# A graph layer with an LSTM and edge attention: scores ahead of values in the last iteration, and two small norm instructions moved from VectorE to GpSimd

## The diff under test

The job lists of all five engines are new. In iterations 0 to 2 VectorE ends a statistic with the aggregation; GpSimd adds epsilon to the variance and multiplies the mean by -1, two more instructions beside its power and product. In the last iteration the scores no longer wait for the values: the log row (`LG`) and the half of the scores of the first two batches (`SD`) go ahead of the other half (`SC`), and the values (`V`) behind it. The node sums are split by half of the edges (`OE`, then `O`), so that the first half waits for one half of the messages; the fourth group of nodes lies in two banks. The last group's norm and store are split between VectorE and ScalarE, and VectorE takes the third group whole. The idle matmuls ahead of `AB` go from 14 to 18.

```diff
 PE_ORDER = """
...
-    L430@4035 OX0@6 GM0@1720 NP1@4 GM1 NP0@3 OX1@5 OX2@4 GM2 GX3 GX2 GX0 GX1 Q1@3 Q0@0 V1@2 V0@1 SC@7 OX3@3 AB0@0
-    AB1@2 MW0@1 MW1@7 O2 O0 O1 O3
...
+    N0@0 L401@273 L400@456 N2@1 N1@2 L411@7034 L410@5607 L421@3415 L420@6043 L431@1750 GM0@2364 L430@1570 NP1@5 GM1
+    NP0@1 OX2@7 GM2 OX0@0 OX1@5 GX2 GX1 GX0 GX3 Q0@1 Q1@6 LG@3 SD SC V0@2 OX3@41 V1@6 AB1@2 AB0@3 MW0@6 MW1@2 OE1 O1
+    OE0 O0 OE2 O2 OE3 O3
...
 ACT_ORDER = """
...
-    XH2 HP1 HP0 GX2 GX0 Q1 Q0 V1 V0 SC MW0 MW1 F2 F0 F1
...
+    TC430 HP1 HP0 GX2 GX0 Q0 Q1 V0 SC V1 MW0 MW1 F1 F0 F3
...
 DVE_ORDER = """
...
-    R420 S420 D420 N2 ST2 C431 C430 S431 NP1 S430 TP1 NP0 TP0 AP1 AP0 LP1 LP0 GX3 GX1 Q1 Q0 SCA SCB AB0 AB1 MW0 MW1
-    VT2 VT0 VT1 VT3 F3
...
+    C430 NP1 S430 TP1 NP0 TP0 AP1 AP0 LP1 LP0 GX1 GX3 Q0 Q1 SCA SCB AB1 AB0 MW0 MW1 VT1 VT0 VT2 VT3 F2 F3
...
-WARM_LAST = 14
+WARM_LAST = 18
...
                     pool.wait_ge(S[made], N[made][at, i])
-                    r = rstd[:, k, :]
+                    r, to = rstd[:, k, :], shift[:, int(kind == "RT"), k, :]
+                    if i < ITERS - 1:
+                        pool.tensor_tensor(r, mv[:, :, k, 1], eps_c[:, 0:1].broadcast_to([128, G]), ALU.add)\
+                            .then_inc(S["variance"], 1)
+                        pool.wait_ge(S["variance"], N["variance"][kind, at, i])
                     pool.tensor_tensor(r, r, half_c[:, 0:1].broadcast_to([128, G]), ALU.pow).then_inc(S[done], 1)
                     if ("A" if kind == "RS" else "F", at, i) not in ACTS:
                         continue
+                    if i < ITERS - 1:
+                        pool.tensor_tensor(to, mv[:, :, k, 0], minus_c[:, 0:1].broadcast_to([128, G]), ALU.mult)\
+                            .then_inc(S["negated" + last[-1]], 1)
+                        pool.wait_ge(S["negated" + last[-1]], N[last][at, i])
                     pool.wait_ge(S[done], N[done][at, i])
-                    to = shift[:, int(kind == "RT"), k, :]
                     pool.tensor_tensor(to, to, r, ALU.mult).then_inc(S[last], 1)
...
                 for b in range(G):
                     ins = dve.bn_aggr(mv[:, b, k, :], stats[:, b, k, :])
+                if i < last:
+                    ins.then_inc(S[done], 1)
+                    return
                 link(ins)
-                TS(shift[:, n, k, :], mv[:, :, k, 0], -1.0, None, ALU.mult)
+                if ("F" if n else "A", str(k), i) in ACTS:
+                    TS(shift[:, n, k, :], mv[:, :, k, 0], -1.0, None, ALU.mult)
                 TS(rstd[:, k, :], mv[:, :, k, 1], EPS, None, ALU.add).then_inc(S[done], 1)
...
+                for b in range(2 if k == 3 else G):
+                    ins = TS(res[:, b, k, :], out_sum(k, i, b), mv[:, b, k, 0:1], rstd[:, k, b:b + 1],
                              ALU.subtract, ALU.mult)
...
+            def scores_of(to, k, start, stop):
+
+                for b in (2 * k, 2 * k + 1):
+                    ins = mm(to[0:16, 0:E], a_blk[:, b, :], qe[:, k, (b % 2) * E:(b % 2 + 1) * E],
+                             start=(start and b == 2 * k), stop=(stop and b == 2 * k + 1))
+                return ins
+
+            def to_nodes(job, ec, start, stop):
+
+                c = int(job[1])
+                for to, cols in out_parts(c) if job[2] == last else [(bank(job), slice(0, G * D))]:
+                    for hl in (HI, LO):
+                        ins = mm(to, sel_s[:, ec, c * 128:(c + 1) * 128], mw[:, hl, ec, cols],
+                                 start=(start and hl == HI), stop=(stop and hl == LO))
                 return ins
...
                 elif kind == "SC":
                     if i == last:
-                        pe.wait_ge(S["log_done"], 1)
-                        mm(bank(job)[0:16, 0:E], ident[0:16, 0:16], log_b[:, :], start=True, stop=False)
+                        pe.wait_ge(S["lrelu_ready"], N["lrelu_ready"]["1", i])
+                        scores_of(bank(("LG", "", i)), 1, False, True).then_inc(S["sc_full"], 1)
+                        continue
...
+                elif kind == "OE":
+                    pe.wait_ge(S["mw_ready"], N["mw_ready"]["0", i])
+                    to_nodes(job, 0, False, False)
                 elif kind == "O":
-                    c = int(at)
+                    if i == last:
+                        pe.wait_ge(S["mw_ready"], N["mw_ready"]["1", i])
+                        to_nodes(job, 1, False, True).then_inc(S["out_full"], 1)
+                        continue
```

More of the change, by code:

```diff
@@ L83 @@
[L83 to L92, removed]
@@ L93 @@
[L93 to L96 removed]
+    U0@0 W@12 U1@3 Z0@4 U2@5 Z1@6 Y0@7 U3@0 Y1@1 Z2@2 H0@3 Y2@4 H1@6 1: U0@7 0: Z3@5 H2@2 1: U1@1 Z0@0 0: Y3@3 P@4
+    1: U2@7 Z1@5 0: H3@2 E@61 L100@347 L101@205 L102@372 1: Y0@4 0: L103@016 L200@527 1: Z2@1 U3@0 Y1@3 2: U0@6 0:
@@ new lines @@
+    L201@752 1: Z3@0 0: L210@7215 1: Y2@6 0: LN@7 L211@2154 L301@371 2: Z0@2 1: Y3@6 2: U1@5 0: L300@403 L311@7216
+    2: Z1@0 0: L310@3425 2: U3@1 0: L321@6704 L320@5321 L400@670 2: U2@4 0: N2@5 L401@321 N1@6 L410@7052 N0@1
+    L411@3670 L420@5216 L421@3705 L430@2167 L431@3501 1: H0@4 H2@7 0: N3@5 1: H1@3 H3@6 2: Y1@2 Y0@0 1: L100@147 2:
+    Z3@5 1: L101@361 2: Z2@2 1: L102@473 2: Y3@6 1: L200@547 3: U1@0 1: L103@315 0: GX3@4 GX1@2 GX2@7 1: L201@036
+    L210@1450 0: GX0@6 1: L211@7314 0: Q0@0 Q1@5 3: Z1@2 1: L301@367 0: SC@1 3: U3@4 U0@0 0: V0@5 1: L300@673
@@ new lines @@
+    L311@2145 0: AB0@3 V1@7 AB1@6 2: Y2@2 1: L321@1457 L310@6105 0: MW1@3 MW0@4 1: L400@726 L320@1053 0: O0@7 1:
+    L401@264 0: O3@0 O1@1 O2@5 1: L410@3764 L411@2135 3: Z0@7 U2@6 1: L420@4123 N0@5 L421@0614 L430@2530 N2@6 N1@1
+    L431@4725 2: H0@3 1: N3@6 2: H1@0 H2@4 H3@7 3: Y0@2 Z2@5 2: L100@160 L102@347 L101@126 L103@034 3: Y1@7 2:
+    L200@120 1: GX0@6 3: Z3@3 2: L201@421 1: GX1@0 3: Y3@3 1: GX3@4 GX2@2 2: L210@7614 L211@7615 L301@402 1: Q0@6
+    Q1@7 3: Y2@1 2: L300@540 1: SC@2 2: L311@7654 1: V0@0 V1@6 2: L310@7253 1: AB1@2 AB0@5 2: L321@0463 1: MW1@7
@@ new lines @@
+    MW0@1 2: L320@5426 1: O2@0 2: L401@371 L400@452 1: O1@6 O0@0 O3@7 2: L410@1345 L411@2603 L420@4512 N2@6
+    L421@0375 L430@4120 N1@6 L431@3715 N0@0 3: H2@4 2: N3@2 3: H0@6 H3@3 H1@7 L102@150 L100@246 L101@371 L103@502
+    L201@463 2: GX3@7 GX2@5 GX1@1 GX0@0 3: L200@645 2: Q1@7 Q0@2 V1@0 V0@6 SC@1 3: L210@4572 L211@3061 2: AB0@2
+    AB1@7 MW0@5 MW1@4 3: L301@361 2: O0@2 3: L300@705 2: O1@4 O3@3 O2@6 3: L311@1207 L310@4561 L321@2073 L320@5461
+    N0@0 L401@273 L400@456 N2@1 N1@2 L411@7034 L410@5607 L421@3415 L420@6043 L431@1750 GM0@2364 L430@1570 NP1@5 GM1
@@ L127 @@
-    TC401 TC400 2: F0 3: i411 g411 f411 o411 TC411 2: F1 3: i410 g410 f410 o410 2: F2 3: i421 g421 o421 TC410 f421
-    2: F3 3: g420 i420 f420 TC421 o420 A0 TC420 i431 g431 f431 XH0 o431 A1 g430 i430 XH1 f430 TC431 A2 o430 TC430
-    XH2 HP1 HP0 GX2 GX0 Q1 Q0 V1 V0 SC MW0 MW1 F2 F0 F1
+    X0 CA0 CA1 CA2 CA3 X1 W U0 X2 U1 X3 Z0 U2 1: X0 0: Y0 Z1 LW Y1 Z2 H0 U3 1: X1 0: H1 Y2 1: U0 X2 0: Z3 H2 1: U1
+    X3 0: Y3 2: X0 1: U2 0: H3 1: Z0 Z1 0: i100 o100 i101 g100 g101 o101 TC100 o102 R100 g102 g103 i103 i102 TC103
@@ new lines @@
+    TC102 TC101 o103 R101 R103 o200 i200 1: U3 0: g200 R102 TC200 2: X2 0: R200 2: U0 0: i201 o201 1: Z2 0: g201 2:
+    X1 0: TC201 i210 R201 g210 f210 1: Y0 Y1 0: o210 TC210 LN R210 g211 1: Y2 0: i211 f211 o211 1: Z3 0: i301 g301
+    TC211 2: Z0 0: R211 o301 TC301 1: Y3 0: R301 g300 o300 2: U1 0: i300 2: X3 0: g311 TC300 f311 R300 o311 i311 2:
+    Z1 0: TC311 g310 o310 i310 f310 R311 TC310 2: U3 0: R310 i321 g321 f321 o321 TC321 R321 i320 g320 f320 o320 i400
+    g400 TC320 TC400 o400 R320 2: U2 0: g401 o401 i401 3: X1 0: TC401 i410 g410 f410 o410 TC410 g411 i411 f411 o411
@@ new lines @@
+    TC411 i420 g420 f420 o420 3: X0 0: g421 TC420 i421 o421 f421 g430 TC421 o430 A1 g431 i431 f430 i430 f431 o431 A0
+    TC430 TC431 1: H0 0: A2 1: H2 H1 H3 0: A3 2: Y1 1: i100 g100 o100 TC100 i101 R100 g101 2: Z3 1: i102 2: Y0 1:
+    g102 o102 o101 TC102 TC101 R102 i200 g200 R101 2: Z2 1: TC200 3: U1 2: Y3 1: o200 i103 0: GX3 1: g103 o103 R200
+    i201 TC103 0: GX2 1: o201 g201 R103 i210 TC201 g210 R201 o210 0: GX0 1: f210 0: GX1 3: X3 1: g211 TC210 i211
+    f211 R210 0: Q0 1: o211 0: Q1 1: g301 o301 i301 TC211 TC301 3: Z1 1: R301 R211 3: U3 0: SC 3: U0 0: V0 1: o300
@@ new lines @@
+    g300 i300 i311 g311 f311 o311 TC311 0: V1 1: TC300 R311 R300 i321 f321 g321 2: Y2 1: o321 TC321 i310 g310 f310
+    R321 o310 TC310 0: MW1 1: R310 i400 0: MW0 1: g400 o400 TC400 g320 i320 f320 o320 TC320 g401 R320 3: X2 1: o401
+    i401 TC401 i410 0: F0 1: g410 f410 o410 g411 i411 f411 o411 TC410 0: F2 1: TC411 0: F1 3: U2 1: g420 i420 f420
+    0: F3 1: TC420 o420 i421 g421 f421 o421 TC421 3: Z0 1: i430 g430 f430 o430 i431 g431 TC430 f431 o431 TC431 A2 A0
+    A1 A3 2: H1 H2 H0 H3 3: Y0 2: i100 g100 o100 i102 TC100 g102 o102 R100 i101 TC102 g101 i103 o101 TC101 g103 R102
@@ new lines @@
```

(137 more changed lines are left out.)

78 lines of the change are left out of this document (10 added, 68 removed).

## The program it belongs to

```python
def reference(x, adj, ...):          # x [16, 512, 128], adj [512, 512]
    h = relu(adj @ (x @ Wg0 + bg0))  # per batch, over nodes
    h = relu(adj @ (h @ Wg1 + bg1))
    for p in 1..4:                   # windows of p nodes; the last node takes the LSTM's last state
        wins = h[:, :nw * p].reshape(B * nw, p, H)
        h[:, idx_p] = lstm_last(Wih[p-1], Whh[p-1], bih[p-1], bhh[p-1], wins)
    x = layernorm(x + h)
    # edge attention, 4 heads, 256 edges (src, dst)
    e = a . leaky_relu(Xq[src] + Xq[dst]) + log(adj[src, dst])
    attn = segment_softmax(e, src)
    Y = segment_sum(attn * Xv[dst], src) @ W_out.T
    return layernorm(x + Y)          # both norms without gain, eps 1e-5
```

## The kernel as it stood

| | before |
|---|---|
| median of 3 runs | 484.51 us (482.5 to 485.33) |
| the profiled execution | 482.21 us, span 480.4 us |
| TensorE busy | 450.4 us, 94% |
| VectorE busy | 379.1 us, 79% |
| ScalarE busy | 356.4 us, 74% |
| GpSimd busy | 95.1 us, 20% |
| chain that ended last | TensorE 58%, VectorE 22%, ScalarE 10%, issue 5%, GpSimd 2%, DMA 2% |

### One profiled run, no edit

How to read it: one execution, slowest core, us unless ns; L and a number is a source line. 1 busy time by engine, 2 the same in 40 slices (tenths; PEclk the granted TensorE clock), 3 DMA queues, 4 the chain that set the end, 5 groups by cost and what they waited for, 6 DMA issues and landing times.

```text
span 480.4 us, 7616 instructions
## 1 busy us (share of the span) xinstructions
PE 450.4 (94%) x2520; PEld 385.8 (80%) x2520; DVE 379.1 (79%) x972; ACT 356.4 (74%) x732; POOL 95.1 (20%) x111
## 2 busy tenths in 40 slices
PE   8999999999999999999999999899989989888952
PEld 7878788899988878999988779889867779877541
DVE  2575798578976888798985999999948888998555
ACT  5373977876667896889778989588779886886403
POOL 3260025011314111022034000031430000326003
PEclk9999999999999999999999999999999999999978
DMA  7800000300012200004013000023140000140002
GB/s 224 297 33 34 3 30 16 111 22 24 24 44 67 65 3 1 1 23 132 23 49 110 18 1 1 1 66 111 46 132 1 1 1 1 49 127 2 0 0 87
DMA packets 29530, 23.77 MB, mean 49 GB/s; under 512 B 2562, under 2 KB 25604, under 8 KB 29236
## 3 DMA queue, kind: packets, MB, share of 16 engines
q1 hardware_dynamic: 28340, 20.15, 13.3%
q0 software_dynamic: 1152, 3.15, 2.2%
HBM read 15.95 MB, written 7.34 MB: 48 GB/s over the span
## 4 chain that ended last, share of the span: by engine, by line
PE 58%; DVE 22%; ACT 10%; issue 5%; POOL 2%; DMA 2%; POOLq 0%; SPq 0%; DVEq 0%; ACTq 0%
PE ps L1053 11%; PE ps L1055 10%; PE ps L1054 10%; PE ps L1109 5%; PE ps L1106 5%; PE ps L1105 5%; ACT gates L592 4%; DVE stats L867 2%; PE ps L1200 2%; PE ps L1282 2%; PE ps L1264 2%; DMA x_in<-x 2%; PE ps L1137 1%; PE ps L1298 1%; ACT res L600 1%
## 5 line engine op out<-in xcount | busy, mean ns | idle before, releaser
L592 ACT ACTIVATE gates<-ps,lbias 128x256 f32<-128x256 f32 (+3 forms) x312 | 160.5, 568 | 22.5 <-PE ps L1109 17.2
L1053 PE MATMUL ps<-h_t,wl_s 128*128 128x256 f32 (+3 forms) x240 | 81.3, 339 | 2.2 <-DVE h_t L928 1.4
L545 POOL TENSOR_TENSOR rstd<-rstd,half_c 128x4 f32<-128x4 f32 x31 | 33.5, 1079 | 247.3 <-DVE rstd L873 247.3
L1054 PE MATMUL ps<-h_t,wl_s 128*128 128x256 f32 (+3 forms) x240 | 78.7, 328 | 0.0
L1055 PE MATMUL ps<-h_t,wl_s 128*128 128x256 f32 (+3 forms) x240 | 78.7, 328 | 0.0
L670 ACT ACTIVATE gates<-cell 128x512 f32<-128x512 f32 (+2 forms) x88 | 45.6, 521 | 21.4 <-DVE cell L821 18.3
L1105 PE MATMUL ps<-rec,wl_s 128*128 128x256 f32 (+3 forms) x192 | 58.6, 312 | 2.3 <-DVE rec L838 1.2
L1106 PE MATMUL ps<-rec,wl_s 128*128 128x256 f32 (+3 forms) x192 | 58.3, 310 | 0.0
L1109 PE MATMUL ps<-rec,wl_s 128*128 128x256 f32 (+3 forms) x192 | 52.8, 315 | 3.9 <-DVE rec L859 3.8
L1053 PEld LDWEIGHTS ps<-h_t,wl_s 128*128 128x128 f32 x240 | 45.2, 189 | 8.1 <-DVE h_t L928 1.9
L600 ACT ACTIVATE res<-res,shift,rstd 128x128 f32<-128x128 f32 x108 | 44.4, 485 | 5.6 <-POOL shift L550 5.4
(11 more groups left out here) (192 smaller groups left out, 1025.4 us busy)
## 6 DMA issues: line engine op xcount, KB each, us to landing
x_in<-x SPq DMA_DIRECT2D x16, 256.0 KB, 3.4
res<-x SPq DMA_DIRECT2D x16, 256.0 KB, 3.0
out<-res SPq DMA_DIRECT2D x16, 256.0 KB, 2.5
rows_d<-res SPq DMA_DIRECT2D x12, 256.0 KB, 2.6
res<-adjT SPq DMA_DIRECT2D x4, 256.0 KB, 5.7
gates<-w_ih SPq DMA_DIRECT2D x1, 1024.0 KB, 7.3
gates<-w_hh SPq DMA_DIRECT2D x1, 1024.0 KB, 9.7
res<-consts SPq DMA_DIRECT2D x1, 449.0 KB, 7.2
```

What stands on the lines that cost most here:

```text
L545: pool.tensor_tensor(r, r, half_c[:, 0:1].broadcast_to([128, G]), ALU.pow).then_inc(S[done], 1)
L592: act.activation(gates[:, s, g, 0:w], gate_bank(p, t, k, i, g)[:, 0:w], ACT.Tanh if g == GG else ACT.Sigmoid, bias=lbias[:, 0, p - 1, g:g ...
L1053: mm(o, l[HI], r[HI], start=start, stop=False)
L1054: mm(o, l[HI], r[LO], start=False, stop=False)
```

## A guess before measuring

The prediction took TensorE to bound the body and the tail to be one chain. It took 1.8 us for the tail and 1.0 us for the body off 484.5 us, giving 481.7 us, range 478.3 to 485.6.

## Measured

The edit saved 0.52% of the run time.

The changed kernel takes 481.71 us (median of 20 runs, 479.89 to 484.43) against 484.8 us for the kernel before (20 runs, 482.45 to 488.29): ratio 0.9948, 95% interval 0.9930 to 0.9967.

The account below looks back on a forecast made before the run.

Parts of the forecast that it names:

- Body: Iterations before the tail: 1.0 us gain, out of 6.9 us of TensorE idle time in the stretch shown.
- VectorE's relief: Iterations 0 to 2: 24 statistics drop two small VectorE instructions, 24 x 0.34 = 8.2 us of VectorE work.
- Scores ahead of values: Tail: second half of the scores ends 1.7 us earlier; after ScalarE's table load, 0.7 us remain.
- the trap: Tail: ScalarE's 1.28 us table load, hidden before, now follows a value copy that waits for the scores.
- Node sums split by halves of the edges: Tail: only half of the first four matmuls (1.00 us) waits for the second half of the input, gaining 0.5 us.
- Last norm split between VectorE and ScalarE: End of the tail: 1.37 us by VectorE alone, now split with ScalarE, gaining 0.6 us.
- the other side: Recurrent steps: the new order of four engines adds some 5 us of TensorE waits, 487.5 us; chance of slower 0.12.

## Looking back

### Why the time was foretold and its reasons were not

The forecast was 481.7 us and the kernel took 481.71 us. That was luck: the forecast added 1.0 us in the body, and in the tail 0.7 us for earlier scores, 0.5 us for split node sums and 0.6 us for a split last norm. Some 2 us of this did not come, and a term that the forecast lacked, TensorE's clock in the tail, was about as large.

**Main cause.** The gain lies in the tail, and most of it is TensorE's granted clock there. With everything of the change but the new tail (new order, epsilon and negated mean on GpSimd, old tail) the kernel took 484.27 us, ratio 1.0007 (0.9984 to 1.0029), where the whole change has 0.9948 (0.9930 to 0.9967). With the whole change but 14 idle matmuls in place of 18 ahead of the spread of the attention weights it took 483.38 us, ratio 0.9987 (0.9970 to 1.0003): four idle matmuls that compute nothing for the output carry 0.39% of the 0.52%, or 1.9 us (0.14% to 0.64%, estimated from the two intervals).

The reason is in the traces. With 14 idle matmuls the messages ran at 1.2 GHz in all four kernels that were traced (the kernel before; epsilon and negated mean moved alone; everything but the new tail; the whole change with 14); with 18 they ran at full clock in two of three (the new tail on the old lists, without and with epsilon and negated mean on GpSimd), but not in the profiled execution of the whole change. So the four matmuls do not hold the clock in every execution. When the clock falls to 1.2 GHz before the messages (in the kernel before 0.4 us ahead of the spread of the weights, in the others at its end or behind it), the 16 message matmuls take 3.75 us instead of 2.02, and from the first message to the first statistics of the last norm 6.42 us pass instead of 4.22. The whole new tail lasts 36.28 us at full clock and 38.81 at the lower one; the old tail, at the lower clock, 39.1 to 39.9.

The spans agree: the shortest of the changed kernel is 477.8 us and with 14 idle matmuls 480.4 us, 2.6 us apart, as the same tail at two clocks is (38.81 - 36.28 = 2.53); 10 of 20 executions of the changed kernel had a mean clock of 0.993 or more, with 14 idle matmuls none of 12 more than 0.987. The forecast copied "14 to 18" into the description and gave it no term.

**Body: 1.0 us forecast, nothing measured.** The step took a share of TensorE's 6.9 us of idle time between 350 and 430 us for VectorE's relief and the new order. With epsilon and negated mean moved alone the kernel took 484.27 us, ratio 1.0002 (0.9974 to 1.0031). This took 5.0 us of busy time from VectorE between 20 and 440 us, not the 8.2 us that the forecast added up from the durations: in the kernel before the second instruction starts 0.08 us after the first, so that a pair holds VectorE for about 0.24 us and not for 0.34 (24 pairs: 5.8 us, an estimate).

```profile
124.28 0.17 DVE L872 TENSOR_SCALAR shift<-mv 128x4 f32<-128x4 f32 x1
124.36 0.16 DVE L873 TENSOR_SCALAR rstd<-mv 128x4 f32<-128x4 f32 x1
```

TensorE stood idle as long as before, 14.1 against 13.5 us of 420. The instructions were real, 0.18 and 0.16 us each, but TensorE's waits did not hang on them; GpSimd does the same in 0.284 and 0.269 us. The new order with it gave nothing either: the ratio without the new tail is 1.0007, and its interval (from 0.9984) shuts out a gain of 1.0 us, or 0.21%.

**Scores ahead of values: 0.7 us forecast, none measured.** The forecast saw the trap and sized it too small. The first scan over the scores does start 1.18 us earlier, counted from the last transposes (454.41 - 443.39 = 11.02 against 453.48 - 441.28 = 12.20), not 1.7: the second half of the input came 0.4 us later (453.28 - 443.39 = 9.89 against 450.78 - 441.28 = 9.50), with the new tail on the old lists just as much (9.90). Then the exponential, whose input is ready at 456.24 (455.83 + 0.41), waits for ScalarE, which has a value copy from 455.53 to 456.13 and behind it the load of the exponential's table, 1.28 us. It starts at 457.44, 14.05 us after the last transposes; before it was 14.07. Of the 1.7 us the forecast gave ScalarE 1.0 us back; ScalarE took all that there was. In the job list of ScalarE the first value copy stands ahead of the exponential, and that copy now waits for the scores. The Trainium skill, "ScalarE: Activation LUTs", section "Step-by-step: what each stage is for", says that the compiler puts the load right in front of the instruction that needs the table; the trace agrees, with the load at 456.14 behind the copy and not in ScalarE's 2.97 idle microseconds ahead of it. That the exponential would start earlier with the first value copy behind it was not tried.

**Node sums split by halves of the edges: 0.5 us forecast, about right.** At full clock the first statistics start 0.78 us after the first matmul behind the last message half (468.35 - 467.57); before it was 1.23 (468.89 - 467.66). At the lower clock the stage from first message to first statistics is 6.42 us with the split and 7.27 without.

**Last norm split between VectorE and ScalarE: 0.6 us forecast, about 0.3 measured.** From the last statistics to the end of the span 6.77 us pass (482.2 - 475.43) against 7.04 (480.4 - 473.36). ScalarE's half cannot start when VectorE's could: it waits for GpSimd's product of shift and scale, until 478.40, and then needs 0.81 us for two blocks.

**Against the other side.** The case of some 5 us more of TensorE waits did not come: by the ratio without the new tail the new order costs nothing that can be measured.

What stays open: the new tail gives more on the new order (0.9948 against 1.0007 without it) than on the old one (0.9978, 0.9949 to 1.0006). The intervals leave room for no difference.

In the profiled executions of the new tail on the old order the clock fell in the body as well: twice, near 395 and 430 us, and with epsilon and negated mean on GpSimd a third time, near 304 us. On the new order it fell there once in each of the three kernels traced, near 306 us; in that of the whole change the stretch of 4 us from 306 us had a mean of 0.57. In the kernel before it did not fall in the body at all. Whether the new order keeps the clock better was not tested apart.

The part of the gain that is not the clock is about 0.13% by the run with 14 idle matmuls, with an interval that reaches zero. Against the kernel with the same lists, 14 idle matmuls and the old tail it is 1.0007 - 0.9987 = 0.0020, or 1.0 us, and the two tails at the lower clock differ by 39.90 - 38.81 = 1.09 us; here too the intervals leave room for zero. That the node sums and the split norm make it up is read from traces at equal clock, not from a run of each alone.

### What to carry to other kernels

In a serial tail, cost TensorE's filler as its own term: look at the granted clock of the tail in the trace, and time the same matmuls at both levels there. Before moving work out of the way of a step, look at what the next engine does just before that step; a table load that was hidden by the old order stands on the path in the new one. Before crediting relief of an engine, name the wait of the limiting engine that ends later because of it; 5 us less work of VectorE ended none.
